# Cross-attention on one Trainium2 core: the bias-key weight is kept by a maximum over one element, later in VectorE's order

### What does this kernel compute?

```python
qh = (q_in @ wq + bq).reshape(b, q_len, H, K)
kh = (kv_in @ wk + bk).reshape(b, t, H, K)
vh = (kv_in @ wv + bv).reshape(b, t, H, K)
kh = jnp.concatenate([kh, jnp.broadcast_to(bias_k, (b, 1, H, K))], axis=1)
vh = jnp.concatenate([vh, jnp.broadcast_to(bias_v, (b, 1, H, K))], axis=1)
logits = jnp.einsum('bqhk,bthk->bhqt', qh, kh) / jnp.sqrt(K)
weights = jax.nn.softmax(logits, axis=-1)
ctx = jnp.einsum('bhqt,bthk->bqhk', weights, vh).reshape(b, q_len, H * K)
return ctx @ wo + bo
```

### What was edited?

`keep_bias` becomes a `tensor_reduce` with a maximum over an axis of one element, in place of a `tensor_scalar` multiply by 1.0. It is called after `turned_low` of the same unit, instead of right after the next unit's `row_max`. Its own wait for the scaled weights (`p3_scaled`) goes; `turned_low`, ahead of it, already waits for the weights to have been scaled, turned and copied. The other instructions and their order stay.

```diff
             def keep_bias(I, s, a):
                 b, h = s % 4, 2 * I - 16 * a + s // 4
-                dve.wait_ge(p3_scaled, 16 * I + 2 * s + 2)
-                nc.vector.tensor_scalar(PB[:, 2 * b:2 * b + 2, bass.ds(h, 1)], P3[:, s % 2, :, T:T + 1], 1.0,
-                                        None, ALU.mult).then_inc(p3_bias, 1)
+                nc.vector.tensor_reduce(PB[:, 2 * b:2 * b + 2, bass.ds(h, 1)].squeeze(2), P3[:, s % 2, :, T:T + 1], AX_X,
+                                        ALU.max).then_inc(p3_bias, 1)
...
                         row_max(I, s)
-                        if lagged(case, s, 1):
-                            keep_bias(I, s - 1, a)
                         for x in later:
                             take_low(a, I, *x)
...
                         invert(I, s)
                         if lagged(case, s, 1):
                             turned_low(I, s - 1)
+                            keep_bias(I, s - 1, a)
                         if lagged(case, s, 2):
                             context_low(I, s - 2)
...
-                keep_bias(I, 7, a)
                 take_low(a, I, *[x for x in products(a, "last", 7) if x[0] == "o"][0])
                 turned_low(I, 7)
+                keep_bias(I, 7, a)
                 context_low(I, 6)
```

### What does the profiler show before the change?

One profiled execution on the slowest core, in us unless ns is written; L12 is line 12 of the kernel. 1 busy time (PEld: TensorE's weight loads), 2 busy tenths in 40 slices (PEclk: granted clock), 3 DMA queues, 4 the chain that ended last, 5 costly groups with the idle time before them and its releaser, 6 DMA issues.

```text
span 1238.9 us, 21056 instructions
## 1 busy us (share of the span) xinstructions
PE 1125.4 (91%) x6736; PEld 857.6 (69%) x6736; DVE 919.2 (74%) x1974; ACT 652.3 (53%) x1616; POOL 335.2 (27%) x438
## 2 busy tenths in 40 slices
PE   6979778977778987998899999999899999999988
PEld 3445335645544433356799999997799999999868
DVE  6467956467765289938799999998688887788962
ACT  3433124365552321143677777776666666666762
POOL 2420000000003410001355555553234343344600
PEclk9989998999998999999899999999999999999999
DMA  6580120200002881123122222210010110020001
GB/s 219 62 109 34 52 79 6 92 20 1 2 1 77 92 171 51 52 51 111 41 69 67 68 68 64 67 51 27 13 36 22 34 34 21 25 66 7 6 1 34
DMA packets 45695, 65.10 MB, mean 53 GB/s; under 512 B 8258, under 2 KB 32324, under 8 KB 44996
## 3 DMA queue, kind: packets, MB, share of 16 engines
q1 hardware_dynamic: 45636, 64.34, 20.7%
HBM read 44.40 MB, written 9.44 MB: 43 GB/s over the span
## 4 chain that ended last, share of the span: by engine, by line
PE 51%; DVE 8%; ACT 2%; issue 1%; POOL 1%; SPq 0%; DMA 0%; DVEq 0%; ACTq 0%
PE bank L827 14%; PE bank L829 14%; PE bank L828 14%; PE bank L897 4%; DVE AR L1447 3%; PE bank L550 2%; DVE AR L1465 1%; PE bank L868 1%; PE bank L305 1%; POOL P L1884 0%; DVE XNT L281 0%; SPq L448 0%; DVE PB L1690 0%; PE bank L675 0%; PE bank L596 0%
## 5 line engine op out<-in xcount | busy, mean ns | idle before, releaser
L1884 POOL TENSOR_TENSOR P<-P,RI 128x257 f32<-128x257 f32 x256 | 151.6, 614 | 262.8 <-DVE RI L1684 262.3
L1249 ACT ACTIVATE P<-bank,NM 128x257 f32<-128x257 f32 x256 | 119.2, 472 | 92.3 <-DVE NM L1673 89.9
L1821 POOL TENSOR_TENSOR AR<-AR 128x512 f32<-128x512 f32 x8 | 8.1, 1038 | 400.7 <-ACT AR L1038 400.7
L539 PE MATMUL bank<-AR,WRK 128*128 128x512 f32 x208 | 98.2, 628 | 3.0 <-ACT AR L1077 2.8
L1673 DVE TENSOR_REDUCE NM<-bank 128x1 f32<-128x257 f32 x256 | 96.8, 415 | 4.5 <-PE bank L829 1.6
L1678 DVE TENSOR_TENSOR PT3l<-bank,PT3h 128x512 fp32r<-128x512 f32 x128 | 86.3, 674 | 10.2 <-ACT PT3h L1239 10.1
L675 PE MATMUL bank<-AR,CONST 128*128 128x512 f32 x144 | 70.9, 641 | 21.4 <-DVE AR L1465 21.3
L1239 ACT CAST PT3h<-bank 128x512 fp32r<-128x512 f32 x128 | 75.9, 593 | 26.0 <-PE bank L897 25.1
L1666 DVE TENSOR_TENSOR X<-bank,X 128x512 f32<-128x512 f32 x128 | 86.7, 677 | 1.6 <-PE bank L868 1.5
L1447 DVE TENSOR_TENSOR_SCAN AR<-AR,S 128x256 f32<-128x256 f32 x128 | 84.0, 729 | 2.0 <-DVE AR L1465 0.5
L1167 ACT ACTIVATE P<-P,NM 128x256 f32<-128x256 f32 x128 | 57.1, 501 | 45.4 <-DVE NM L1579 45.4
(11 more groups left out here) (208 smaller groups left out, 3368.6 us busy)
## 6 DMA issues: line engine op xcount, KB each, us to landing
AR<-AR SPq DMA_DIRECT2D x80, 128.0 KB, 6.9
keys<-AR SPq DMA_DIRECT2D x32, 256.0 KB, 2.0
WQK<-in_w SPq DMA_DIRECT2D x32, 256.0 KB, 2.6
KV<-keys SPq DMA_DIRECT2D x16, 512.0 KB, 3.3
KV<-in_w SPq DMA_DIRECT2D x2, 2048.0 KB, 8.0
WV<-in_wv SPq DMA_DIRECT2D x16, 256.0 KB, 2.6
WO<-in_w SPq DMA_DIRECT2D x32, 128.0 KB, 2.0
WRK<-in_wrk SPq DMA_DIRECT2D x1, 3200.0 KB, 12.3
```

Of the source, the lines that this page charges most:

```text
L539: last = nc.tensor.matmul(banks[bank][:, :], w[:, col + stride * c + P * m:col + stride * c + P * m + P], rhs[:, 4 * c + 2 * hf:4 * c + 2 ...
L1249: nc.scalar.activation(P3[:, s % 2, tt, 0:T + 1], banks[tt][:, 0:T + 1], ACT.Exp, bias=NM3[:, s % 2, tt:tt + 1], accum_out=RS3[:, s % 2, t ...
L1884: nc.gpsimd.tensor_tensor(P3[:, s % 2, tt, 0:T + 1], P3[:, s % 2, tt, 0:T + 1], RI3[:, s % 2, tt:tt + 1].to_broadcast([P, T + 1]), ALU.mul ...
```

### How fast was the old version?

| what | value |
|---|---|
| time, median of 3 runs (lowest to highest) | 1238.98 us (1235.89 to 1240.16) |
| profiled execution: own time / span in the trace | 1240.7 us / 1238.9 us |
| busy: PE, PEld (weight load), DVE, ACT, POOL | 1125.4, 857.6, 919.2, 652.3, 335.2 us |
| busy share: PE, DVE, ACT, POOL | 91%, 74%, 53%, 27% |
| mean granted TensorE clock | 0.968 |
| of the stretch from 700 to 760 us (first cross-attention): PE, DVE, ACT, POOL busy | 60.00, 54.34, 45.16, 34.87 us |
| of the stretch from 1000 to 1060 us (second): PE, DVE, ACT, POOL busy | 60.00, 50.77, 40.05, 24.71 us |

### What was predicted before the run?

The prediction took TensorE to bound the stage that the change touches. From 1238.98 us it took off 2.5 us, out of 4.0 us of TensorE's waits, giving 1236.5 us, with a range of 1233.0 to 1239.5 us.

### Did it help?

The edit hardly moved the run time (-0.33%).

The kernel with the change takes 1233.66 us, the median of 8 runs (1231.48 to 1235.19); the kernel before, run beside it, takes 1238.91 us (1235.47 to 1240.16). The ratio is 0.9967 with a 95% interval of 0.9953 to 0.9981: faster by 0.19% to 0.47%. The profiled execution took 1233.98 us, its span is 1232.2 us.

A forecast was written before the change was run, and what follows sets the result against it.

The forecast's parts named there:

- The hold: VectorE's copy: the multiply waits until a running GpSimd operation ends, 1.08 us against 0.16 us; a maximum is unlikely to.
- The VectorE time that comes free: VectorE's 128 copies, 71.2 us together, would need 20 us at 0.16 us each; about 51 us come free.
- Little of it is on the path: TensorE is already fed; held copies delay it only in the last units of each cross-attention, where VectorE is late.
- The size: Both cross-attentions: 2.5 us saved out of 4.0 us of TensorE waits for GpSimd's scaled weights and `Q3l`.
- the list: TensorE's listed waits over both cross-attentions: 3.1 us for GpSimd's scaled weights, 2.2 us for `Hl`, 0.9 us for `Q3l`.
- The new place: The copy's later place on VectorE delays nobody, since its readers need it units later.
- The forecast's way to a slower time: Maximum held too, delaying the context's low part 0.5 us in 16 of 128 units: 8 us, 1247 us; slower chance 0.04.

### Why was the prediction right, and where its steps were off?

The kernel takes 1233.66 us where 1236.5 us was forecast, inside the forecast range; the ratio is 0.9967 (0.9953 to 0.9981). The main cause is that in the last pair of heads of each cross-attention VectorE is the late engine, and there the multiply, held by GpSimd for up to 1.1 us, delayed the inverse of the row sum, then GpSimd's scaling, then TensorE. Without the held copies these two stretches of TensorE's work are 1.14 us (11.04 to 9.90) and 1.47 us (16.78 to 15.31) shorter.

The time fell by 5.25 us where 2.5 us was forecast, and 0.9967 lies just beyond the 0.3% within which the forecast put it with a chance of 0.74. Only 2.9 us of the drop are shown to be the change's; that the rest stayed inside the range is the range's width and luck, not the mechanism.

- **The hold.** The forecast read, from one long and one short copy, that the multiply waits for a running GpSimd operation. It does: 76 of 128 copies were long, and all 76 ended within 0.03 us of the end of a GpSimd operation. With only the instruction exchanged and the place kept, all 128 took about 0.147 us though 75 of them ran beside GpSimd, and the kernel's ratio was 0.9981 (0.9968 to 0.9995). Its reason was weaker than its result: it held the maximum to be free because other VectorE operations keep their length beside GpSimd. The row maximum does (0.413 us beside a GpSimd operation, 0.418 us without), but the small subtraction that makes the low part of the bias key is lengthened too, in 30 of 32 instances. The Trainium skill's page "SBUF — State Buffer", section "Who interferes with whom", says that `tensor_scalar` can contend with GpSimd for a shared pair of ports, and that on trn2 `tensor_reduce` never does. The traces agree with both: 0 of 128 maxima held, 76 of 128 multiplies.
- **The VectorE time that comes free.** Forecast 51 us, measured 52 us (71.2 to 18.9).
- **Little of it is on the path.** Right, and more sharply than thought: in the middle of the cross-attentions the steps from one unit's turn on TensorE to the next (mostly 3.95 to 4.00 and 5.34 to 5.39 us) are the same to 0.05 us, nearly all to 0.01 us, with and without the held copies. With the new form in the last pairs alone, multiplies of 58.6 us stayed in the other units, and the last pairs still gained 2.6 us.
- **The size.** The forecast took 2.5 us out of 4.0 us of TensorE's waits that it listed, 3.1 us for GpSimd's scaled weights and 0.9 us for `Q3l`. The unit steps show 2.88 us. Its size was near, but the list was not the ceiling that it was taken for. Of the 3.1 us, 1.5 us went; the other 1.6 us stay, 0.5 us of it at the very first turn, which no copy precedes. Of `Q3l` it had the wrong wait: the 0.9 us follow the layer norm between the cross-attentions, and were 0.9 us again in a second trace of the kernel with the change. The wait that went was one of 0.46 us for the `Q3l` behind the held copy, which the profile puts down to "issue" and the forecast did not count. The last 0.9 us were in the unit steps but in no listed wait.
- **The rest of the measured difference.** The medians of the first measurement differ by 5.25 us, and the two traces by 6.7 us of span. Of the latter, 2.9 us lie ahead of the first changed instruction, where the granted clock stood at its lower level for 71.7 us before and 64.9 us after, and 1.0 us between the cross-attentions, where a spell of low granted clock fell differently. A second trace of the kernel before began its cross-attentions at 607.92 us, not 610.69, again with 64.9 us at the lower level, and had no such spell between them. Timed once more on another chip, the whole change gave 0.9986 (0.9969 to 1.0002). That the change does more than the 2.9 us in its own stretches is not shown.
- **The new place.** The forecast said that it delays nobody, and that is right. It did not see that the place alone would do: with the multiply kept and only moved, the ratio was 0.9980 (0.9966 to 0.9994), because there the copy mostly meets GpSimd just ahead of the end of the first of two scalings and takes 0.20 us in the mean and 0.40 us at most, in place of 0.56 and 1.24 us. The exchange and the move are two cures for one delay, not two gains. The forecast's way to a slower time, a maximum that is held too, did not occur.

### What carries over to other kernels?

Look for a tiny VectorE operation whose length ranges from 0.15 to over 1 us and whose long instances each end with a GpSimd operation: here it was being held. It can be exchanged for a form that isn't, or moved to where GpSimd is about to finish; here either alone was enough. What that is worth is set by the few units in which VectorE is late, not by the busy time that comes free: here 52 us became 2.9 us. Compare two traces by the start of each unit on the bounding engine, since here that told effects of 0.2 us from several us of spread elsewhere.

### What did the runs show of the hardware that was not expected?

- A held VectorE operation is not kept waiting for both of two GpSimd operations issued back to back: with the multiply kept and only moved, 69 of its 128 instances took longer than 0.2 us, and 60 of these ended within 0.03 us of the end of the first of two scalings. The one that began at 825.26 us ended 0.54 us ahead of the end of the pair (824.83 + 1.18 us).
- Another small VectorE operation shows the same signature and is still there: the low part of the bias key (`K3l` from two SBUF operands, 128 x 8). In the kernel before 30 of its 32 instances were longer than 0.2 us, up to 0.86 us, all 30 ending within 0.03 us of the end of a GpSimd operation; in the kernel after 24 of 32 were, up to 1.22 us. The same section of the Trainium skill's page "SBUF — State Buffer" says that a VectorE instruction with two SBUF inputs contends with a GpSimd instruction that reads SBUF, and these rows agree. What it is worth was not tried.
- In seven traces the first turn of the cross-attentions, with the same code ahead of it, came between 604.89 and 610.69 us, a spread of twice the effect of the change, and the granted clock stood at its lower level for 58.0 to 78.5 us before it. The layer-norm stretch between the cross-attentions took 27.59 to 29.19 us, the longer times with a spell of low granted clock.
